# Where eight weight conversions, the bias addition and the C products stand in the opening rounds of a sequence-block kernel

## The diff under test

GpSimd converts the first four of the eight integer weight pieces, VectorE converts the other four, between its gate instructions for chunk 0 (after tiles 1, 3, 5 and 6). GpSimd adds the output bias to the residual input after low parts 3 to 6 of y, where it did so ahead of the first gate. TensorE issues the first three C products before the output projection, in banks 0, 1 and 3, and each later one in front of output block k where it stood behind block k. VectorE splits float pieces 3, 4 and 5 before the convolution of chunk 1, prepares the high and low parts of the state h after the first step of the last convolution pair, and converts x for chunk 2 after tile 5. The seventh z projection moves ahead of the h products, and ScalarE runs four recurrence steps where it ran six between the first high parts.

```diff
--- before.py
+++ after.py
@@ -214,6 +214,7 @@
         acc_bank = [ctx.enter_context(nc.psum_tensor(f"acc{n}", [P, 512], F32)) for n in range(4)]
         work = [ctx.enter_context(nc.psum_tensor(f"work{n}", [P, 512], F32)) for n in range(4)]
         ZBANK, H_BANK = 3, 2
+        CH_FIRST = (0, 1, 3)
         XP_BANK = (3, 0, 3, 0, 3, 0, 0, 3)
...
         s_wact_hi = sem("weights_hi_part_act")
         s_wconv = sem("weights_converted")
-        s_wq = sem("ffn_converted")
+        s_wq = sem("ffn_converted_pool")
+        s_wq_dve = sem("ffn_converted_dve")
...
             + [("q1", g) for g in range(4)] + [("q2", g) for g in range(4)]
         N_FLOAT = 6
         HI_ACT = (2, 3, 4)
+        Q_POOL = 4
 
...
+        def q_parts(n):
+
+            kind, g = PIECES[n]
+            raw = stage[n % 2].bitcast(I32)
+            if kind == "q1":
+                return q1[:, g, :], raw
+            return q2[:, 4 * g:4 * g + 4, :], raw.rearrange("p (a b) -> p a b", a=4)
+
...
             def load_piece(n):
                 kind, k = PIECES[n]
 
-                if n >= N_FLOAT + 2:
+                if n >= N_FLOAT + 2 + Q_POOL:
+                    sp.wait_ge(s_wq_dve, n - 2 - N_FLOAT - Q_POOL + 1)
+                elif n >= N_FLOAT + 2:
                     sp.wait_ge(s_wq, n - 2 - N_FLOAT + 1)
...
@@ -710,14 +723,14 @@
                     xp_evac(1, e, work[(e + 2) % 4])
                 gate_tanh_first(4)
                 gate_tanh_first(5)
+                gate_tanh_first(6)
                 h3_evac(0)
-                gate_tanh_first(6)
                 gate_tanh_first(7)
                 u_part_evac(1, work[2])
                 carry(1)
                 y_hi(0, 0)
                 u_evac(1, work[2])
-                counts = (6, 6, 6, 8, 8, 8, CHAIN_B - 42)
+                counts = (4, 4, 4, 8, 8, 8, CHAIN_B - 36)
                 for n in range(7):
                     for t in range(sum(counts[:n]), sum(counts[:n + 1])):
                         h_step(1, t)
@@ -779,6 +792,12 @@
                 dve.wait_ge(s_xhi, nth(c, 4, k + 1))
                 nc.vector.tensor_tensor(xT_ring[:, slot, 1, k, :], xT_raw[:, k % 2, :], xT_ring[:, slot, 0, k, :],
                                         ALU.subtract).then_inc(s_xlo, 1)
+
+            def ffn_weights(n):
+
+                dve.wait_ge(s_stage[n % 2], 16 * (n // 2 + 1))
+                dst, raw = q_parts(n)
+                nc.vector.tensor_scalar(dst, raw, -128.0, 1.0, ALU.add, ALU.mult).then_inc(s_wq_dve, 1)
 
             def x_lo_first(c, k):
                 dve.wait_ge(s_xhi, nth(c, 4, k + 1))
@@ -1004,25 +1023,30 @@
                 split_piece(2)
                 for pair in range(1, 4):
                     conv_pair(0, pair)
+                split_piece(3)
                 for k in range(KD):
                     x_lo_first(1, k)
-                split_piece(3)
+                split_piece(4)
                 keep_tail(0, 0)
                 keep_tail(0, 1)
-                split_piece(4)
                 setup_ct()
-                for pair in range(4):
+                split_piece(5)
+                for pair in range(3):
                     conv_pair(1, pair)
-                    if pair == 0:
-                        split_piece(5)
-                    if pair == 2:
-                        h_parts(0)
+                conv_step(1, 3, 0, 0)
+                h_parts(0)
+                for j in range(KC):
+                    for i in range(2):
+                        if (j, i) > (0, 0):
+                            conv_step(1, 3, j, i)
                 for e in range(KE):
-                    gate_v(0, e, work[e % 2])
+                    gate_v(0, e, work[CH_FIRST[e % 3]])
                     if e >= GATE_POOL:
                         gate(0, e, th_first[e])
                         y_hi(0, e)
-                    if e == 4:
+                    if e in (1, 3, 5, 6):
+                        ffn_weights(N_FLOAT + Q_POOL + (1, 3, 5, 6).index(e))
+                    if e == 5:
                         x_lo(2, 0, 0)
                         x_lo(2, 0, 1)
                 keep_tail(1, 0)
...
             def ffn_weights(n):
 
-                kind, g = PIECES[n]
                 pool.wait_ge(s_stage[n % 2], 16 * (n // 2 + 1))
-                raw = stage[n % 2].bitcast(I32)
-                dst = q1[:, g, :]
-                if kind == "q2":
-                    raw, dst = raw.rearrange("p (a b) -> p a b", a=4), q2[:, 4 * g:4 * g + 4, :]
+                dst, raw = q_parts(n)
                 nc.gpsimd.tensor_scalar(dst, raw, -128.0, 1.0, ALU.add, ALU.mult).then_inc(s_wq, 1)
 
             def body(R):
@@ -1111,16 +1131,16 @@
             nc.gpsimd.memset(ct3[:, :], 0.0).then_inc(s_pool0, 1)
             pool.wait_ge(s_const, 16 * 7)
             pool.wait_ge(s_pool0, 3)
-            for n in range(N_FLOAT, len(PIECES)):
+            for n in range(N_FLOAT, N_FLOAT + Q_POOL):
                 ffn_weights(n)
-            for t in range(TT):
-                x_bias(0, t)
             gate(0, 0, th_first[0])
             for e in range(1, GATE_POOL):
                 gate(0, e, th_first[e])
                 y_lo(0, e - 1)
             for e in range(GATE_POOL - 1, KE):
                 y_lo(0, e)
+                if e < GATE_POOL - 1 + TT:
+                    x_bias(0, e - GATE_POOL + 1)
             rounds(body)
 
 
@@ -1417,23 +1437,25 @@
                 pe.wait_ge(s_wconv, 4)
                 z_proj_first(4)
                 z_proj_first(5)
+                z_proj_first(6)
                 pe.wait_ge(s_xp, 16)
                 h_select(0)
-                z_proj_first(6)
                 z_proj_first(7)
                 pe.wait_ge(s_ct, 2)
-                ch_proj(0, 0, work[0], None)
-                ch_proj(0, 1, work[1], None)
+                for e in range(3):
+                    ch_proj(0, e, work[CH_FIRST[e]], None)
                 u_proj(1, work[2], None)
                 pe.wait_ge(s_wconv, N_FLOAT)
                 for k in range(KE):
+                    if 0 < k < KE - 2:
+                        ch_proj(0, k + 2, work[CH_FIRST[(k + 2) % 3]], (s_v, k))
                     for t in range(TT):
                         out_proj(0, k, t, (s_th, 8))
                     if k == 0:
                         u_select(1, work[2], None)
-                    if k + 2 < KE:
-                        ch_proj(0, k + 2, work[k % 2], (s_v, k + 1))
-                pe.wait_ge(s_wq, len(PIECES) - N_FLOAT)
+                pe.wait_ge(s_v, 8)
+                pe.wait_ge(s_wq, Q_POOL)
+                pe.wait_ge(s_wq_dve, len(PIECES) - N_FLOAT - Q_POOL)
 
             first_rounds()
             rounds(body)
```

## The program it belongs to

```python
x_proj, z = split(x @ W_in + b_in)              # 512 -> 1024 + 1024
xc = causal_conv4(x_proj) + conv_b              # each channel alone
h_t = tanh(xc_t @ A + h_(t-1))                  # 16 states, one step after the other
y = sigmoid(z) * (h_t @ C.T + Dp * xc_t)
x = layernorm(x + y @ W_out + b_out)
w1, w2 = (fc1_q - 128) * scales1, (fc2_q - 128) * scales2   # int32, groups of 128
z2 = silu(layernorm(x) @ w1 + fc1_bias) @ w2 + fc2_bias     # 512 -> 2048 -> 512
return layernorm(x + residual + 0.5 * z2)       # residual: the input of this layer
```

## Baseline

| | before |
|---|---|
| time, median of 3 runs (lowest to highest) | 2231.83 us (2231.83 to 2232.36) |
| profiled execution: time, span | 2231.0 us, 2229.2 us |
| TensorE matmul busy | 2099.5 us (94%) |
| VectorE busy | 1785.5 us (80%) |
| ScalarE busy | 1622.8 us (73%) |
| GpSimd busy | 1231.9 us (55%) |
| mean granted TensorE clock | 0.987 |

### One profiled run, no edit

How to read it: one execution, slowest core, us unless ns; L and a number is a source line. 1 busy time by engine, 2 the same in 40 slices (tenths; PEclk the granted TensorE clock), 3 DMA queues, 4 the chain that set the end, 5 groups by cost and what they waited for, 6 DMA issues and landing times.

```text
span 2229.2 us, 32110 instructions
## 1 busy us (share of the span) xinstructions
PE 2099.5 (94%) x10112; PEld 940.0 (42%) x10112; DVE 1785.5 (80%) x2781; ACT 1622.8 (73%) x3220; POOL 1231.9 (55%) x975
## 2 busy tenths in 40 slices
PE   7689999999999999999999999999999999998976
PEld 3233444444444444444444444444444444444432
DVE  7667787988878788787888879788797888876777
ACT  5466877778787777877777777777877777777565
POOL 0416646375563747647375564647646375664746
PEclk9899999999999999999999999999999999999989
DMA  5300101000000100101000010100101000000000
GB/s 208 142 10 1 39 1 48 10 29 29 20 31 9 44 14 20 38 1 48 10 29 29 20 39 1 48 10 23 36 8 41 10 29 29 20 20 1 39 15 24
DMA packets 14824, 68.14 MB, mean 31 GB/s; under 512 B 1936, under 2 KB 2576, under 8 KB 9408
## 3 DMA queue, kind: packets, MB, share of 16 engines
q1 hardware_dynamic: 14656, 66.10, 8.4%
HBM read 49.32 MB, written 16.78 MB: 30 GB/s over the span
## 4 chain that ended last, share of the span: by engine, by line
PE 75%; issue 9%; DVE 8%; ACT 5%; POOL 2%; DMA 1%; DVEq 0%; ACTq 0%; POOLq 0%; SPq 0%
PE work L1254 9%; PE work L1131 8%; PE work L1132 8%; PE work L1133 8%; PE work L1255 8%; PE work L1242 8%; PE work L1243 7%; PE acc L1131 4%; PE acc L1132 4%; PE acc L1133 4%; DVE ffn_tmp L873 3%; DVE zT L893 2%; PE acc L1190 1%; PE work L1273 1%; PE work L1284 1%
## 5 line engine op out<-in xcount | busy, mean ns | idle before, releaser
L873 DVE SCALAR_TENSOR_TENSOR ffn_tmp<-work,par,ffn_tmp 128x512 f32<-128x512 f32 x768 | 572.7, 746 | 147.5 <-PE work L1243 121.0
L1061 POOL TENSOR_TENSOR zT<-zT,tmp 128x512 f32<-128x512 f32 x416 | 542.8, 1316 | 174.3 <-ACT tmp L541 169.9
L1054 POOL TENSOR_TENSOR f_ring<-ffn_tmp,f_ring 128x512 f16<-128x512 f32 x256 | 317.9, 1242 | 471.2 <-ACT f_ring L526 471.2
L893 DVE SCALAR_TENSOR_TENSOR zT<-work,par,zT 128x512 f32<-128x512 f32 x544 | 404.6, 745 | 182.7 <-PE work L1255 182.5
L541 ACT ACTIVATE tmp<-work,par 128x512 f32<-128x512 f32 x416 | 284.3, 684 | 252.5 <-PE work L1255 251.7
L1254 PE MATMUL work<-f_ring,q 128*128 128x512 f16 x1024 | 390.0, 381 | 32.7 <-DVE ffn_tmp L873 15.7
L1242 PE MATMUL work<-nT,q 128*128 128x512 f16 x1024 | 390.0, 381 | 15.3 <-ACT zT L534 8.3
L1131 PE MATMUL work<-xT_ring,win 128*128 128x512 f16 x992 | 376.8, 380 | 21.7 <-DVE win L775 13.5
L1243 PE MATMUL work<-nT,q 128*128 128x512 f16 x1024 | 389.2, 380 | 0.0
L1255 PE MATMUL work<-f_ring,q 128*128 128x512 f16 x1024 | 388.1, 379 | 0.0
L1133 PE MATMUL work<-xT_ring,win 128*128 128x512 f16 x992 | 376.5, 379 | 0.0
(11 more groups left out here) (104 smaller groups left out, 2827.4 us busy)
## 6 DMA issues: line engine op xcount, KB each, us to landing
xr<-x_dram SPq DMA_DIRECT2D x16, 1024.0 KB, 4.9
out_dram<-x1b SPq DMA_DIRECT2D x15, 1024.0 KB, 3.8
conv_acc<-xT_dram SPq DMA_DIRECT2D x28, 512.0 KB, 3.7
x1b<-q_dram SPq DMA_DIRECT2D x4, 1024.0 KB, 5.5
ffn_tmp<-q_dram SPq DMA_DIRECT2D x4, 1024.0 KB, 4.8
x1b<-win_dram SPq DMA_DIRECT2D x2, 1024.0 KB, 7.9
ffn_tmp<-win_dram SPq DMA_DIRECT2D x2, 1024.0 KB, 8.7
xr<-xT_dram SPq DMA_DIRECT2D x2, 512.0 KB, 4.8
```

Source lines behind the costliest of these rows:

```text
L873: nc.vector.scalar_tensor_tensor(fa[:, s % 2, :], bank(c, "fc1", (s, g))[:, :], col(COL_S1 + KD * s + g), fa[:, s % 2, :], ALU.mult, ALU.a ...
L893: nc.vector.scalar_tensor_tensor(zT[:, m, :], src[:, :], scale, zT[:, m, :], ALU.mult, ALU.add).then_inc(s_zd, 1)
L1054: nc.gpsimd.tensor_tensor(f_ring[:, s % 3, 1, :], fs[:, s % 2, :], f_ring[:, s % 3, 0, :], ALU.subtract).then_inc(s_flo, 1)
L1061: nc.gpsimd.tensor_tensor(zT[:, m, :], zT[:, m, :], tmp[:, m - 2, :], ALU.add).then_inc(s_zp, 1)
```

## Expected

In the opening rounds, to about 142 us, TensorE was not the limit but waited 20.5 us for GpSimd's low parts and 4.0 for h. 14.5 + 0.6 + 6 - 1.8 - 1 = 18.3 us saved gave 2213.5 us, range 2206 to 2220.

## Measured

The edit saved 0.91% of the run time.

| | before | after |
|---|---|---|
| time, median (lowest to highest) | 2231.83 us (2231.17 to 2232.36) | 2212.45 us (2210.47 to 2213.32) |
| span of the profiled execution | 2229.2 us | 2210.7 us |
| first output block starts | 101.50 us | 87.85 us |
| second output block starts | 111.78 us | 97.48 us |
| round 2 starts on TensorE | 142.42 us | 124.98 us |

The ratio of the times is 0.9909, with a 95% interval of 0.9897 to 0.9922: the kernel is 19.4 us faster. Of this, 17.4 us are there when round 2 begins.

The account below looks back on a forecast made before the run.

Parts of the forecast that it names:

- the loop: Behind block 1: C products ahead of the blocks take a block's length out of product, VectorE, gate, low part; 6 us.
- The 4 us at block 2: Output block 2: the saving there from C products issued ahead of the blocks, 4 us, with some 2 more later.
- The second term: Output blocks 0 and 1: the first starts 14.5 us earlier; two recurrence steps fewer give the second 0.6 us.
- The steps to it: Before block 0: GpSimd's four conversions done about 69, h products 78, C products 82, first gate 83, first low part 87.
- The term that was mis-sized on the other side: VectorE's added work: 1.8 us for conversions, mostly in the gate stretch, plus 1 us for chunk 2's input.
- the conversions on VectorE: Four at 1.22 us, three in the gate stretch, about 3.5 us, half exposed; 1.8 us in the sum.
- the input of chunk 2: On VectorE: perhaps 1 us of added cost.
- GpSimd's queue of conversions and bias additions: Before the first gate: eight conversions, each held up by a staging load, and 4.92 us of bias additions delay block 0.
- the hold-up: Convolution steps on VectorE: 4.42 us for four, apparently held up by conversions; they come earlier, without a size of their own.
- The forecast's strongest way to a slower kernel: VectorE conversions over twice 1.22 us, GpSimd stopped, chunk 2's input late: 20 us and more, ending at 2234; chance of slower 0.02.
- Its other two parts: In the slower case: VectorE's conversions stop GpSimd meanwhile, and chunk 2's input comes late; no separate sizes.

## Looking back

### Why the prediction was right

The forecast was 18.3 us less, 2213.5 us; measured were 19.4 less, 2212.45 us. The total is right, but it is made of terms that were off in opposite directions, and that they cancel is luck: one term measured 2.4 us more than forecast, another cost 2.4 us more.

The main cause of the gain is the new place of the C products. With only that part put back the kernel took 2221.41 us, 9.0 us more; with only that part made in the old kernel it took 2222.73 us, 9.05 us less. So about half of the 19.4 us is this part, and it needs none of the others. The reason is a loop: product, gate sum on VectorE, gate, low part on GpSimd, output block. With only this part put back, gate sums 2, 3 and 4 waited 8 to 9 us each for a product that stood behind a whole block. The forecast had the loop right and sized it at 6 us, 4 at block 2 and 2 later; it measured 8.4 us in the traces (from block 1 to round 2 it is 35.9 us with the products behind, 27.5 with them in front). The 4 us at block 2 were about right, a wait of 4.36 us. What the forecast did not count is that TensorE runs block 2 at a granted clock of 0.50 behind this wait, 5.1 us against 2.6, which is 2.5 us by itself.

The second term was the earlier start of the output blocks. Forecast were 14.5 us at block 0 and 0.6 more at block 1; the traces show 13.65 us (101.50 to 87.85) and 14.3 (111.78 to 97.48). The steps to it were close: four conversions done at 69.56 (forecast 69), h products at 78.51 (78), C products at 81.69 (82), first gate at 83.00 (83).

The term that was mis-sized on the other side is what the moved work costs between the gates. Forecast were 1.8 us for the conversions on VectorE and 1 us for the input of chunk 2, 2.8 in all. The measured sum is 5.2 us: with the products behind, block 1 to round 2 took 30.6 us in the old kernel and 35.9 with the conversions, the bias additions and the input of chunk 2 in their new places. The size depends on the order in which the parts are added: in the old kernel with the products moved alone the same stretch took 20.7 us, so there the products take 9.9 us off it and the moved work puts 6.8 back. The conversion itself was sized right, 1.22 us; what failed was to count only its own duration. It runs beside low parts on GpSimd, which then took 2.07 instead of 1.16 us, and the two conversions of chunk 2's input took 3.32 us beside GpSimd's work, where they took 1.29 us in the kernel with the products moved alone. TensorE waited 3.20 us ahead of block 6 and had a mean granted clock of 0.69 behind that wait. With three conversions moved into VectorE's idle gap the kernel took 2206.98 us, 5.5 less, of which some 2.3 may be the clock in blocks 0 and 1, which differed behind equal waits.

So at round 2 the sum is 14.30 - 5.24 + 8.38 = 17.44 us, against the 18.3 forecast. The spans of the two profiled executions differ by 18.5 us, the median times by 19.4; the last one to two us lie behind the start of round 2 or in the spread of the runs, and were not traced further.

What the forecast lumped together: it gave the earlier first block one term of 14.5 us and told it mainly by GpSimd's queue of conversions and bias additions. In the old kernel this queue was indeed the last, but only by some 7.6 us (an estimate): the gate sums ran at 89.23 us, the first gate at 97.66. The other half of the 14.7 us by which the first gate came earlier is VectorE's, whose first gate sum came at 82.17 instead of 89.23. In the traces it gains this from 4.7 us of idle time ahead of the convolution, which the earlier splits fill, and from four groups of convolution steps that were lengthened beside a conversion on GpSimd, by about 1.6 us each, where there were six. The forecast named the hold-up ("apparently held up by conversions") but gave it no term.

The runs with one part put back show VectorE's side alone, because the other parts keep the queue short. With all eight conversions back on GpSimd it finished at 82.75, idled 8.52 us and still gated 8.3 us later than now, because its conversions hold up VectorE's convolution steps, through which the h and C products come. That kernel took 2213.81 us, not separable from 2212.45. With the 4.92 us of bias additions back ahead of the gates, the first block came 5.1 us later in the same way, and the time was 2211.56 us, again the same. With piece 5 split late again, GpSimd still idled 7.19 us before the first gate, and the kernel took 2214.52 us. So each of the three by itself is worth 2 us or nothing here. What they are worth together is not shown by a run of its own: the kernel with all parts but the products' place changed took 2221.41 us, 10.1 to 10.4 us less than the old one, and that includes the earlier h products, the moved z projection and the shorter recurrence steps, none of which was taken out alone.

The Trainium skill, page GPSIMD Engine Reference, section Specifications, says that GpSimd's memory interfaces are shared with VectorE, with contention for instructions of VectorE that read two inputs from SBUF or run in a two-port mode. The traces agree: convolution steps, which read two tensors from SBUF, took 6.00 us for four under conversions of GpSimd against 2.73 us alone, while gate sums, which read one of their tensors from PSUM, took 0.75 us beside GpSimd's work too. The first step of a convolution reads one tensor and was held up as well, 2.58 us for two against 1.00; which port mode it runs in no trace shows.

The forecast's strongest way to a slower kernel, conversions at more than twice 1.22 us on VectorE, did not come: they took 1.22 us, and 1.86 beside GpSimd's first gates. Its other two parts came in a small form, low parts of 2.07 us and an input of chunk 2 converted in 3.32 us; they are in the 5.2 us above, not in 20.

### What to carry to other kernels

In a loop over several engines, each of which works in program order, issue the small product that feeds the next tile ahead of the large block of this one; here that was worth 9 us for one more bank and no work removed. When work is moved from one of GpSimd and VectorE to the other, or into the idle time of one, price what it does to the other engine's instructions beside it, and place it where both stand idle. An earlier first block is not an equal gain at the end: starts of block 0 from 87.85 to 95.38 us gave times that the runs cannot tell apart, 2211.56 to 2213.81 us, since what had been moved away from the start came back between the gates. When several parts relieve the same queue, putting one back does not show what the queue cost, because the others keep it short.

### What the runs showed of the hardware

In the rows below an instruction of GpSimd and one of VectorE hold each other up, and the one that starts second hardly advances until the other has ended. One convolution step that takes 0.74 us alone took 2.38 beside a conversion of 2.49 us on GpSimd, 1.64 us longer in 1.83 us of overlap. The rows are from the kernel with the conversions in the gap; VectorE first:

```profile
68.58 2.38 DVE L827 SCALAR_TENSOR_TENSOR conv_acc<-xp,par,conv_acc 128x512 f32<-128x512 f32 x1
```

GpSimd in the same run:

```profile
67.92 2.49 POOL L1102 TENSOR_SCALAR q<-ffn_tmp 128x2048 f16<-128x2048 int32 x1 [1.98 <-DMA ffn_tmp<-q_dram]
```

The other way round, in the changed kernel, a low part of GpSimd beside a gate sum of VectorE, which doesn't hold it up, and one beside a conversion that ran from 108.39 to 109.61 us, 0.91 us longer in 1.06 us of overlap:

```profile
105.09 1.16 POOL L1095 TENSOR_TENSOR y_ring<-gy,y_ring 128x512 f16<-128x512 f32 x1 [1.09 <-DVE y_ring L945]
...
108.55 2.07 POOL L1095 TENSOR_TENSOR y_ring<-gy,y_ring 128x512 f16<-128x512 f32 x1 [1.09 <-DVE y_ring L945]
```

A wait of TensorE of 3.50 us was followed by a block mostly at the half clock in the changed kernel (matmuls 0.43 us apart, 1.2 GHz) and by one at the full clock in the kernel with the conversions in the gap (0.21 us apart, 2.4 GHz). That made 1.7 us of difference in this one block, so a pair of traces does not price a wait of this length more closely than that.
